# Block tables in 32-bit entries, and an edge sort on 128 partitions that scatters its first 96 columns early, in a four-layer graph network

## The diff under test

Two things are changed together. The tables of block numbers (`WTAB0`, `WTAB1`, the tables `TW0`, `TW1` in memory that they are loaded from, and the tile from which those are written) have 32-bit entries where they had 16-bit ones; the code that reads them is the same. And the sort works on 128 partitions of 782 columns (the last partition is filled up with a block number that matches none, and its surplus records go to places that nothing reads). Its packing of the records comes ahead of the placing. After the counts `place` finds the places of the first 96 columns in all 25 blocks, and hands them to GpSimd, which scatters 88 of them before it looks at the flag for unordered edges; then VectorE goes on with the other 686 columns. The flag is summed over the partitions by a matmul where it was a reduction on GpSimd, and the engines wait for each other behind it only if the edges are unordered.

```diff
+SCOL = 782
+TAILC = E - 127 * SCOL
+CUT = 96
+DUMP = 7 * 16384 - 1
+FAR = 255 << 8
...
-SC_FIRST = 96
+SC_BRANCH, SC_FIRST = 88, 130
...
+        WTAB = sb("WTAB", [64, NTB * 128], I32)
...
+        WTAB0, WTAB1 = WTAB[0:1, :], WTAB[32:33, :]
...
-        WTAB0 = sb("WTAB0", [1, NTB * 128], I16)
-        WTAB1 = sb("WTAB1", [1, NTB * 128], I16)
...
-        I16A = sb("I16A", [128, 16], I16)
+        TWI = sb("TWI", [128, 16], I32)
...
-        TW0 = dram("TW0", (NTB, 128), I16)
-        TW1 = dram("TW1", (NTB, 128), I16)
+        TW0 = dram("TW0", (NTB, 128), I32)
+        TW1 = dram("TW1", (NTB, 128), I32)
...
+        def load_edges(e, to, ap, s):
+
+            e.dma_start(to[0:127, :], ap[0:127 * SCOL].rearrange("(p c) -> p c", c=SCOL)).then_inc(s, 16)
+            e.dma_start(to[127:128, 0:TAILC], ap[127 * SCOL:E].rearrange("(p c) -> p c", p=1)).then_inc(s, 16)
...
-            v = RA[0:EP, k * EC:(k + 1) * EC]
+            v = RA[:, k * EC:k * EC + SCOL]
...
+            def place(c, key, nb, padded, msk, scn, pos, posi, work, name, t_sem, t_val, first=None):
+
+                ep, ec = key.shape
...
+                cut = CUT if first else 0
+                if first:
+                    for b in range(nb):
+                        m, q = msk[b % 2].bitcast(I32)[:, 0:cut], FIRST[:, b * cut:(b + 1) * cut]
+                        v.wait_ge(c.sem, c.n)
+                        v.tensor_scalar(m, key[:, 0:cut], float(b), None, ALU.is_equal).then_inc(c.sem, c.one())
+                        v.wait_ge(c.sem, c.n)
+                        v.tensor_tensor_scan(q, work2[0:ep, 0:cut], m, offs[0:ep, b:b + 1], ALU.mult, ALU.add).then_inc(c.sem, c.one())
+                        v.wait_ge(c.sem, c.n)
+                        v.copy_predicated(pos[:, 0:cut], m, q).then_inc(c.sem, c.one())
+                    v.wait_ge(c.sem, c.n)
+                    v.tensor_copy(posi[:, 0:cut], pos[:, 0:cut]).then_inc(c.sem, c.one(first))
                 for b in range(nb):
-                    m = msk[b % 2].bitcast(I32)
+                    m = msk[b % 2].bitcast(I32)[:, cut:ec]
+                    start = FIRST[:, (b + 1) * cut - 1:(b + 1) * cut] if first else offs[0:ep, b:b + 1]
                     v.wait_ge(c.sem, c.n)
-                    v.tensor_scalar(m, key, float(b), None, ALU.is_equal).then_inc(c.sem, c.one())
+                    v.tensor_scalar(m, key[:, cut:ec], float(b), None, ALU.is_equal).then_inc(c.sem, c.one())
                     v.wait_ge(c.sem, c.n)
-                    v.tensor_tensor_scan(scn, work2[0:EP, :], m, offs[0:EP, b:b + 1], ALU.mult,
-                                         ALU.add).then_inc(c.sem, c.one())
+                    v.tensor_tensor_scan(scn[:, cut:ec], work2[0:ep, cut:ec], m, start, ALU.mult, ALU.add).then_inc(c.sem, c.one())
                     v.wait_ge(c.sem, c.n)
-                    v.copy_predicated(pos, m, scn).then_inc(c.sem, c.one())
+                    v.copy_predicated(pos[:, cut:ec], m, scn[:, cut:ec]).then_inc(c.sem, c.one())
                 v.wait_ge(c.sem, c.n)
-                v.tensor_copy(posi, pos).then_inc(c.sem, c.one(name))
+                v.tensor_copy(posi[:, cut:ec], pos[:, cut:ec]).then_inc(c.sem, c.one(name))
...
-            v.memset(pos0, 0.0).then_inc(prep.sem, prep.one())
-            own_done(prep)
-            cum0 = place(prep, wk, NW, True, msk, wscan, pos0, posi0, ST[:, 0:160], "pos", s_prep_t, 0)
-
-
-            own_done(prep)
+
+
             v.tensor_scalar(v0, slot(0), 255, 21, ALU.bitwise_and, ALU.logical_shift_left).then_inc(prep.sem, prep.one())
-            v.wait_ge(s_dst, 16)
+            v.wait_ge(s_dst, 32)
+            own_done(prep)
             v.tensor_scalar(wi, slot(1), 8, None, ALU.logical_shift_left).then_inc(prep.sem, prep.one())
             own_done(prep)
             v.tensor_tensor(v0, v0, wi, ALU.bitwise_or).then_inc(prep.sem, prep.one())
-            v.wait_ge(s_types, 32)
+            v.wait_ge(s_types, 64)
             own_done(prep)
             v.tensor_tensor(v0, v0, slot(2), ALU.bitwise_or).then_inc(prep.sem, prep.one("v0"))
+            v.wait_ge(s_const, 18)
+            own_done(prep)
+            cum0 = place(prep, wk, NW, True, msk, wscan, pos0, posi0, ST[:, 0:160], "pos", s_prep_t, 0, first="pos_first")
...
-            v.memset(ST[:, 620:621], 0.0).then_inc(prep.sem, prep.one())
-            own_done(prep)
-            v.tensor_reduce(ST[0:EP, 620:621], wi, AX_X, ALU.max).then_inc(prep.sem, prep.one("flag_max"))
-            v.wait_ge(s_flag, 1)
-            v.tensor_copy(FLG, ST[:, 621:622]).then_inc(prep.sem, prep.one("flag"))
+            own_done(prep)
+            v.tensor_reduce(ST[:, 620:621], wi, AX_X, ALU.max).then_inc(prep.sem, prep.one("flag_max"))
+            v.wait_ge(s_prep_t, 3)
+            v.tensor_copy(FLG, PS[3][:, 0:1]).then_inc(prep.sem, prep.one("flag"))
...
-            v.tensor_copy(I16A[:, 0:NTB], W0F).then_inc(prep.sem, prep.one("tw0"))
+            v.tensor_copy(TWI[:, 0:NTB], W0F).then_inc(prep.sem, prep.one("tw0"))
...
+            t_.wait_ge(prep.sem, prep.at["flag_max"])
+            t_.matmul(PS[3][:, 0:1], ONES[:, :], ST[:, 620:621], start=True, stop=True).then_inc(s_prep_t, 1)
...
-            p.partition_all_reduce(ST[:, 621:622], ST[:, 620:621], 128, RMAX).then_inc(s_flag, 1)
+            p.iota(rs(4).bitcast(I32), pattern=[[-1, SCOL]], base=DUMP, channel_multiplier=0).then_inc(s_const, 1)
+            p.wait_ge(s_const, 17)
+            p.tensor_copy(rs(2), rs(4).bitcast(I32)).then_inc(s_const, 1)
+
+
+            def scatter(c):
+                if c >= 8:
+                    p.wait_ge(s_put[c % 8], 16 * (c // 8))
+                p.indirect_dma_start(REC0, bass.IndirectOffsetOnAxis(ap=posi0[:, c:c + 1], axis=0), v0[:, c:c + 1],
+                                     None).then_inc(s_put[c % 8], 16)
+
+            p.wait_ge(prep.sem, prep.at["pos_first"])
+            p.wait_ge(s_pad, 16 * (NTB + 1))
+            for c in range(SC_BRANCH):
+                scatter(c)
...
+            for c in range(SC_BRANCH, SC_FIRST):
+                if c == CUT:
+                    p.wait_ge(prep.sem, prep.at["pos"])
                 scatter(c)
...
-            for c in range(SC_FIRST, EC):
+            for c in range(SC_FIRST, SCOL):
                 scatter(c)
```

More of the change, by code:

```diff
@@ L136, in program @@
         prep = Count(sem("prep_v"))
-        s_prep_t, s_flag = sem("prep_t"), sem("flag_max")
+        s_prep_t = sem("prep_t")
         s_join = sem("join")
@@ L200, in rs, with rsg @@
         def rs(k):
+            return ringf[:, k * EC:k * EC + SCOL]
+        def rsg(k):
             return ringf[0:EP, k * EC:(k + 1) * EC]
@@ L204, in program @@
         FLG = SI[:, 41:42]
+        FIRST = RB[:, 0:NW * CUT]
         BUFS = [RECA, RECB]
-        EID = rs(4).bitcast(I32)
+        EID = rsg(4).bitcast(I32)
         VP = RB[0:EP, 0:2 * EC].bitcast(I32).rearrange("p (c k) -> p c k", k=2)
-        GKI, GPI = rs(3).bitcast(I32), RB[0:EP, 4 * EC:5 * EC].bitcast(I32)
+        GKI, GPI = rsg(3).bitcast(I32), RB[0:EP, 4 * EC:5 * EC].bitcast(I32)
         GROWS = RB[0:EP, 5 * EC:5 * EC + 16 * 128].rearrange("p (a d) -> p a d", d=128)
@@ L326, in place @@
                     v.tensor_scalar(msk[b % 2], key, float(b), None, ALU.is_equal, ALU.add,
-                                    accum_out=cnt[0:EP, b:b + 1]).then_inc(c.sem, c.one())
+                                    accum_out=cnt[0:ep, b:b + 1]).then_inc(c.sem, c.one())
                 c.at[name + "_counted"] = c.n
@@ L364, in _ @@
             msk = [slotb(1, F32), slotb(2, F32)]
-            v.wait_ge(s_const, 16)
+            v.memset(RA[96:128, 0:4 * EC].bitcast(I32).rearrange("p (k c) -> p k c", c=EC)[:, :, TAILC:SCOL],
+                     FAR).then_inc(prep.sem, prep.one())
+            v.memset(slotb(0)[96:128, TAILC - 1:SCOL], FAR).then_inc(prep.sem, prep.one("tails"))
             v.memset(work2, 1.0).then_inc(prep.sem, prep.one())
-            v.wait_ge(s_src, 16)
+            v.wait_ge(s_src, 32)
+            own_done(prep)
             v.tensor_scalar(wi, slot(0), 8, None, ALU.arith_shift_right).then_inc(prep.sem, prep.one())
@@ L370, in _ @@
             v.tensor_copy(wk, wi).then_inc(prep.sem, prep.one())
-            v.memset(pos0, 0.0).then_inc(prep.sem, prep.one())
+            v.tensor_scalar(v0, slot(0), 255, 21, ALU.bitwise_and, ALU.logical_shift_left).then_inc(prep.sem, prep.one())
+            v.wait_ge(s_dst, 32)
             own_done(prep)
-            cum0 = place(prep, wk, NW, True, msk, wscan, pos0, posi0, ST[:, 0:160], "pos", s_prep_t, 0)
-            own_done(prep)
-            v.tensor_scalar(v0, slot(0), 255, 21, ALU.bitwise_and, ALU.logical_shift_left).then_inc(prep.sem, prep.one())
-            v.wait_ge(s_dst, 16)
             v.tensor_scalar(wi, slot(1), 8, None, ALU.logical_shift_left).then_inc(prep.sem, prep.one())
@@ L411, in _ @@
                 v.wait_ge(s_gen_iota, 1)
```

(64 more changed lines are left out.)

19 lines of the change are left out of this document (7 added, 12 removed).

## The computation

```python
h = jnp.maximum(_layernorm(x, axis=-1), 0.0)
x = x + _L0_gnn_ref(src, edge_type_200, dst, h, ...)
# in L0: three times  tanh((segment_sum(rel_w[rels][:, None] * h[tails], heads) + h) @ W)
#        then         segment_sum(softmax(e)[:, None] * x[tails], heads)
h = jnp.maximum(_layernorm(x, axis=-1), 0.0)
x = x + _L1_gnn_ref(h, edge_index, ...)            # attention: softmax over the edges of each dst
h = jnp.maximum(_layernorm(x, axis=-1), 0.0)
x = x + _L2_gnn_ref(h, edge_index, edge_attr_128, ...)   # mean of x_nei[src] + edge_attr @ W.T by dst
h = jnp.maximum(_layernorm(x, axis=-1), 0.0)
x = x + _L3_gnn_ref(h, edge_index, edge_type_2, ...)     # message by edge type, summed by dst
```

## The kernel as it stood

| what | value |
|---|---|
| time, median of three runs | 10,860.57 us (10,860.16 to 10,883.17) |
| the profiled execution: time, span | 10,869.67 us, 10,867.9 us |
| busy in the span: TensorE, VectorE, ScalarE, GpSimd | 6,401.3, 6,138.6, 1,212.8, 6,442.4 us |
| mean granted clock of TensorE | 0.694 of full speed |
| VectorE counts the 25 blocks | 15.43 to 41.12 us |
| VectorE places the 25 blocks (three operations each) | 44.30 to 134.63 us |
| GpSimd begins to scatter | 150.55 us |
| the records are packed | 135.25 to 138.43 us |
| VectorE waits for the read-back of the sorted records | 133.84 us, up to 1,377.07 us |
| first gather of the first round of layer 0 | 1,386.66 us |

### Its profile

The page is one execution under the profiler, slowest core; times in us unless marked ns, Lnnn a source line. Parts: engine busy times, 40 slices in busy tenths (PEclk is TensorE's granted clock), DMA queues, the critical chain, the costliest instruction groups (busy, mean ns, idle before and its releaser), DMA issues. The chain is left out here.

```text
span 10867.9 us, 114972 instructions
## 1 busy us (share of the span) xinstructions
PE 6401.3 (59%) x20679; PEld 3989.2 (37%) x20679; DVE 6138.6 (56%) x20621; ACT 1212.8 (11%) x3342; POOL 6442.4 (59%) x6535
## 2 busy tenths in 40 slices
PE   0577356556555665555666656777773555575555
PEld 0334222223333333333323335666662333343333
DVE  6566467765555545555666665666666444444444
ACT  0000000000000000001333323333330000010000
POOL 3777766665666666665555534554445666626665
PEclk9887666777666666666666666677676777766666
DMA  2223211112111211112111111111111111121112
GB/s 39 52 63 64 53 42 44 44 44 52 46 46 46 43 55 46 46 46 49 42 41 41 42 39 34 37 37 36 36 30 50 42 43 42 42 47 46 46 46 53
DMA packets 392309, 486.57 MB, mean 45 GB/s; under 512 B 134290, under 2 KB 297944, under 8 KB 391350
## 3 DMA queue, kind: packets, MB, share of 16 engines
q0 software_dynamic: 206816, 377.82, 15.0%
q1 hardware_dynamic: 181770, 99.98, 3.2%
q10 hardware_dynamic: 3020, 1.36, 0.1%
HBM read 443.16 MB, written 37.85 MB: 44 GB/s over the span
## 5 line engine op out<-in xcount | busy, mean ns | idle before, releaser
L1185 PE MATMUL PS<-OH,RING 128*128 128x256 f32 x9684 | 4004.4, 558 | 2818.6 <-DVE OH L602 888.4
L1185 PEld LDWEIGHTS PS<-OH,RING 128*128 128x128 f32 x9684 | 2300.2, 267 | 4502.4 <-issue 1610.5
L1697 POOL DMA_INDIRECT RING<-TAB,IDX x2418 | 2317.2, 958 | 1293.6 <-issue 665.2
L614 DVE TENSOR_TENSOR RA<-RA,PS 128x256 f32 x2418 | 1003.5, 415 | 1462.1 <-issue 615.4
L614 DVE TENSOR_TENSOR RB<-RB,PS 128x256 f32 x2424 | 1016.5, 419 | 1138.4 <-issue 627.0
L1713 POOL DMA_INDIRECT RING<-TABQ,IDX x806 | 779.5, 967 | 596.7 <-PE PS L1271 309.1
L1676 POOL DMA_INDIRECT REC<-RC x800 | 953.9, 1192 | 264.1 <-issue 242.2
L1697 POOL DMA_INDIRECT RING<-TABM,IDX x808 | 769.5, 952 | 544.2 <-issue 199.7
L602 DVE TENSOR_SCALAR OH<-IOTA,KEY,WE 128x256 f32<-128x256 f32 x2418 | 1020.1, 422 | 124.7 <-DVE RC L574 57.4
L1697 POOL DMA_INDIRECT RING<-TABN,IDX x808 | 769.3, 952 | 540.6 <-PE PS L1185 287.3
L1271 PE MATMUL PS<-OH,RING 128*128 128x256 f32 x1612 | 768.4, 617 | 432.5 <-ACT OH L1517 244.3
(11 more groups left out here) (371 smaller groups left out, 6529.3 us busy)
## 6 DMA issues: line engine op xcount, KB each, us to landing
RING<-in_edge_attr_dram SPq DMA_DIRECT2D x808, 64.0 KB
RING<-TAB,IDX POOLq DMA_INDIRECT x2418
RING<-TABN,IDX POOLq DMA_INDIRECT x808
RING<-TABM,IDX POOLq DMA_INDIRECT x808
RING<-TABQ,IDX POOLq DMA_INDIRECT x806
REC<-RC POOLq DMA_INDIRECT x800
TAB<-HN SPq DMA_DIRECT2D x18, 512.0 KB, 3.2
RING<-TABG,IDX POOLq DMA_INDIRECT x544
```

The costliest lines, as they stand in the source:

```text
L614: v.tensor_tensor(sl, sl, PS[k % 4][:, 0:WN], ALU.add).then_inc(s_ad, 1)
L1185: t_.matmul(PS[t % 4][:, 0:WN], GD[:, t % 16, :], OH[:, t % 4, :], start=True, stop=True).then_inc(s_mm, 1)
L1697: p.indirect_dma_start(GD[:, t % 16, :], None, table, bass.IndirectOffsetOnAxis(ap=idx[:, t:t + 1], axis=0)).then_inc(s_ring[t % 16], 16)
```

## On the chip

Slower: a run takes 1.6% more time than it did.

| | us |
|---|---|
| before, median | 10,860.37 (10,851.19 to 10,883.17) |
| after, median | 11,043.1 (11,020.52 to 11,057.02) |
| after / before | 1.0164, 95% interval 1.0153 to 1.0176 |

A forecast was written before the change was run, and what follows sets the result against it. Two bounds: table loads stalling VectorE in the gather passes, and the scatter before the first round. Savings of 560, 200, 160 and 105 us, some 1,020 us in sum, slightly discounted, gave 9,870 us, range 9,600 to 10,250.

The forecast's parts named there:

- The edge-feature pass is hidden behind the scatter: Before the first round: the scatter sets the end, and the edge-feature pass's 51 loads are hidden behind it.
- The scatter starts near 72 us, and 18 columns are saved: 105 us less: Sort: scans of 96 columns start the scatter near 72 us, not 150.6; 18 columns fewer save 27 us; 105 us in all.
- A 32-bit load takes about 0.9 us: Gather passes: loading 16 table entries of 32 bits takes an estimated 0.9 us, 2.7 us less each.
- The rival by which each register costs the same whatever the width: Table loads: 224 ns a register whatever the width, only the sort gains, 10,755 us; chance one in seven.
- Most of a load lies on the path: 560 us in the sum passes (2.2 us a load), 200 in the softmax pass, 160 in the attention pass: Gather passes: cheaper loads save 560 us over 255 sum-pass loads, about 200 over 102 softmax loads, 160 in attention.
- other stalls that grow when loads shrink: Gather passes: stalls such as "remote" may grow when loads shrink, so the sum of some 1,020 us is discounted slightly.
- The rival that ended on the right side: Sort: loads unchanged, shared memory ports slow scattering beside the placing until the early start is lost; about 10,870 us; slower 0.02.

The follow-up runs named there:

- the paced run: The changed kernel with a GpSimd fill of 128x256 ahead of each scatter, waited for, and nothing left out: 10,603.18 us.

## Review

### Why the kernel became slower: the denser scatter starved the engines beside it, and the tables gave a little over a quarter of what was forecast

**The main cause.** GpSimd issues the scatters back to back. With 125 partitions an issue takes 1.19 us and the next follows 0.30 us later; with 128 it takes 0.97 to 1.09 us, so that they go out 1.27 to 1.40 us apart. From about 357 us to the end of the scatter, the other engines then advance only with the scatters: VectorE mostly starts one of its small operations every 1.40 us, SyncE's register and semaphore instructions take 0.70 us (median) where they took 0.014 us, each tile of edge features needs four instructions of SyncE and takes 5.60 us, exactly four scatters, and the features arrive at 12 GB/s instead of 63. The pass over the edge features had lain hidden behind the scatter, its last load issued at 1,206 us, 180 us ahead of the first gather. It now issues its last load at 1,744 us, 509 us behind the last scatter, and the first round of layer 0 waits for it: first gather at 1,795.4 us instead of 1,386.7, +409 us. The runs show that it is the scatter: with it on 125 of the 128 partitions (the other three left out), and nothing else changed, the kernel took 10,513.3 us where the one before took 10,800.26 on the same chip, and the first gather came at 1,351.5 us. They also show that it is the scatters following each other so closely without a pause, not the 128 partitions as such: with a fill by GpSimd before each scatter, which set them about 1.6 us apart, on all 128 partitions and with all the work done, the kernel took 10,603.18 us beside 10,804.73 us before. And it isn't the amount of data: with only 112 partitions scattered, just as densely, it took 10,949.51 us. The distance alone isn't the whole condition: from 296 to 313 us the scatters were 1.27 us apart too, and VectorE ran three operations a microsecond beside them. What makes the hold-up set in stays open.

**"The edge-feature pass is hidden behind the scatter."** This was an assumption that I carried over from the trace of before, and the step that made the kernel slower. It was hidden by some 160 us (last load issued at 1,206 us, last scatter at 1,370 us), and I took its own pace as given while I changed the engine beside it. The same 400 us in which 739 VectorE instructions ran before held 144. So a start forecast to come 105 us earlier came 409 us later.

**"The scatter starts near 72 us, and 18 columns are saved: 105 us less."** The scans were sized well, the way to them was not: the scatter began at 144.6 us. While the new loads of 127 partitions came in, the DMA engines moved some 25 GB/s in all, where they had moved some 220 with 125 partitions, and VectorE stood 84 us in three waits for them. With the same transfers cut into 112 and 15 partitions (and the scatter on 125), the scatter began at 68.5 us and the time fell from 10,513.3 to 10,445.32 us. The Trainium skill's "DMA: Bandwidth & Descriptors" (section "Why a DMA increments its semaphore by 16 and not by 1") states that a transfer is given to the largest number of engines up to 16 that divides the slowest dimension of both its sides, and names 127 partitions as a case for one engine; by that rule 112 go to 16. The trace agrees: a busy share of 0.06, one engine of 16, and 25 GB/s with 127 partitions, against 265 to 292 GB/s cut. The 18 columns and the shorter issues did bring the end of the scatter forward, by 135 us (1,370.4 to 1,234.9); it was no longer the scatter that the first round waited for.

**"A 32-bit load takes about 0.9 us."** Right in kind, a little low: 1.10 us, where 16-bit entries took 3.59 us on VectorE and 3.79 on TensorE. The rival by which each register costs the same whatever the width, and the loads stay as they are, fell with it: 1,098/16 = 69 ns a register. The Trainium skill's "Runtime: NRT & Kernel Launch" (Instruction fetch mechanics) puts a load at about 200 ns a register even in bulk; the 16-bit loads agree (3,586/16 = 224 ns), the 32-bit loads here do not.

**"Most of a load lies on the path: 560 us in the sum passes (2.2 us a load), 200 in the softmax pass, 160 in the attention pass."** This term, 920 us, was mis-sized more than any other. In the trace the three rounds, the mean and the typed pass gained 35 us, the softmax pass 27 and the attention pass 143; with the tables alone changed, the kernel gained 258 us (0.9762 of before, 0.9746 to 0.9779). So the forecast would have failed without the starved engines too: the best of the kernels with all of the change but for the scatter, on 125 partitions and with the loads cut in two, came to 0.9663 of before, where 10,250 us, the upper end of the range, would have been 0.944. I had read one place where a load was followed by a wait of TensorE and then of GpSimd, and multiplied it by the number of loads. With nearly all loads left out (the tiles are then added to other blocks, as much work as before), the kernel gained only 65 us more, and the mean and typed passes nothing: their pace isn't set by the loads. I had allowed for other stalls that grow when loads shrink, with a discount of some 30 us; the term was too large by about 660. In 900 us of the typed pass VectorE's add waited 469 us before, 476 after and 463 with nearly no loads; as the part under "issue" fell (196, 39, 26 us), "remote" and the wait for TensorE's product grew. A load there, as far as these waits show, fills time that VectorE would have waited anyway. What sets the pace of these passes was not settled: GpSimd's own issues account for about 1.25 us of the 1.44 us that a tile of the typed pass takes, and the other 0.19 us weren't tracked down. Only the attention pass, where TensorE's loads went from 3.79 to 1.10 us and VectorE's from 3.59, gained near to the forecast of 160 us; which of the two gave it wasn't parted.

**The rival that ended on the right side** had the loads unchanged and the scatter slowed beside the placing, at 10,870 us. Its sign was right by luck, its mechanism wrong: the loads became cheaper, the scatter faster. What went slow was everything beside the scatter.

The balance in the trace: +409 us at the start, −204 in the passes and −31 between them and at the end make the +173 us between the two spans. Beside the forecast, the start is off by 514 us (105 us less expected) and the passes by 716 (920 less expected).

### What to carry to other kernels

A stage that is hidden behind another is hidden at the pace of the trace that shows it; before the engine beside it is made faster, ask what the hidden stage shares with it, and how many microseconds of slack it has (here some 160). A cost that ends in one visible wait is worth its price only if the pass becomes faster when the cost is taken away, and the cheap test is to leave it out altogether: leaving out nearly all loads would have shown that the sum passes don't follow them. And the number of partitions of a transfer is no detail: 127 cost a plain transfer most of its rate, and 125 or 128 decided how closely the scatters followed each other.

### What the runs showed of the hardware

- Indirect scatters of GpSimd issued back to back, of 4-byte records, can hold up the other engines when they follow each other closely enough. At 1.27 to 1.40 us apart (128 and 112 partitions) SyncE's small instructions take 0.70 us and VectorE's pass runs at a fifth of its pace. The hold-up has degrees: of SyncE's register and semaphore instructions from 500 to 900 us, 175 of 205 took 0.6 to 0.8 us in after, 124 of 1,114 before (1.49 us apart), 38 of 1,430 with 125 partitions and 32-bit tables (1.49 us), and none of 1,638 at about 1.6 us with a pause. Nor does it come with the spacing at once, as the stretch from 296 to 313 us shows. Which resource the engines lose in this, and whether a pause alone would break it, stays open.
- A scatter on 128 or 112 partitions is issued in 0.94 to 0.97 us at the least, one on 125 in 1.18.
- While direct transfers of 127 partitions ran, the DMA engines moved some 25 GB/s in all, at a busy share of 0.06; with each cut into 112 and 15 partitions it was 265 to 292 GB/s.
- TensorE's granted clock was 0.50 of full speed, its lower level of 1.2 GHz, from 500 to 900 us of after, where it was busy for 85.81 us of 400; in the paced run it was 1.00, the level of 2.4 GHz, in the same stretch, with 338.68 us busy. So the starved stage was given the slower clock as well.
- 16 register loads of 32 bits take 1.10 us in one instruction, of 16 bits 3.59 us (VectorE).
